# An adaLN attention block on eight cores: weighing of both modulation columns moved, keys and queries in turn, squares folded on VectorE, another order at the last heads

### Which function is being tuned?

```python
mod = silu(c) @ wmod                      # c (4, 512), wmod (512, 6*512)
sa, ca, ga, sb, cb, gb = mod              # six vectors of 512 per batch entry
ga, gb = sign(.) * max(|.|, 0.25)
h = layernorm(x) * (1 + ca) + sa          # x (4, 256, 512)
q, k, v = h @ Wq + bq, h @ Wk + bk, h @ Wv + bv    # each 512 -> 4096
q, k = rms_norm(q) * gq, rms_norm(k) * gk          # over all 4096 columns
attn = softmax(q k^T / sqrt(128))         # 32 heads of 128
x = x + ga * ((attn @ v) @ Wo + bo)
h = layernorm(x) * (1 + cb) + sb
x = x + gb * (h @ W^T + bias + lora(h))   # 8 low-rank terms of rank 16
```

### Which lines change?

For the first modulation, column block 0 is now multiplied wholly on TensorE. For blocks 1 to 3 VectorE weighs both the shift and the scale columns, 256 wide, ScalarE does the first product of blocks 1 and 2, and one multiplication with ones for each half sums them. The last tile of block 3 goes to TensorE directly. The first two heads of keys are issued in five pieces between these sums. The weights of keys and queries come in turn, and TensorE takes keys and queries in turn. All squares of keys and queries are added up on VectorE before TensorE sums them over the partitions. The values of two chunks instead of one go ahead of that sum. For the last heads ScalarE copies the attention output ahead of the exponential, two banks hold the last two outputs, and the last group of values is copied later. In the tail the attention part is added to the last projections on VectorE in place of a multiplication with the identity. The warm-up has 20 multiplications in place of 14.

```diff
-WARM = 14
+WARM = 20
...
-WHOLE_HI = 5
-WEIGH_STEP = [2, 3, 4, 6, 7, 8, 10, 11, 12, 14, 15, 16, 18, 19, 20, 22]
+WEIGH_STEP = [0, 2, 3, 4, 6, 7, 8, 10, 11, 12, 14, 15, 16, 18, 19, 20]
...
-GATE_STEP = 7
-GATE_WORK = (23, 24, 25, 26, 27, 27)
+GATE_STEP = 6
+GATE_WORK = (22, 23, 24, 25, 25, 25)
...
-STREAM_ORDER = [("k", 0), ("q", 0)] + [(j, p) for p in range(1, PAIRS - 1) for j in "qk"] + [("k", PAIRS - 1), ("q", PAIRS - 1)]
+STREAM_ORDER = [(j, p) for p in range(PAIRS) for j in "kq"]
...
-BY_HEAD = (("k", 0), ("k", 1))
+BY_HEAD = (("k", 0), ("k", 1), ("k", 2))
...
+                if i + 2 >= KT:
+                    n = i + 2 - KT
+                    sp.dma_start(first_k[:, n], wk[0, :, n]).then_inc(head_in[0][n], 16)
+            for i in range(1, 3):
...
+            def weigh_first(i):
+                act.wait_ge(mod1_in[i], 16)
+                act.wait_ge(silu_ready, 1)
+                nc.scalar.activation(mod1_acc[:, i - 1], mod_w1[:, i, 0], ACT.Copy, scale=silu[:, 2, 0:1]).then_inc(mod1_first, 1)
+
+            weigh_first(1)
+            weigh_first(2)
             for k in range(KT):
                 affine(k)
-            square_k(0)
             hi_head(2)
+            hi_head(3)
             act.wait_ge(small_in, 16)
-            square_q(0)
-            hi_head(3)
             for p in range(1, PAIRS):
-                if p > 1:
-                    square_k(p - 1)
-                if p + 1 < PAIRS:
-                    square_q(p)
-                if p <= WHOLE_HI:
+                square_q(p - 1)
+                if p == 1:
+                    square_k(0)
+                    hi_head(4)
+                    hi_head(5)
+                elif p + 1 < PAIRS:
                     hi_w(p + 1)
-                if WHOLE_HI <= p and p + 2 < PAIRS:
-                    hi_w(p + 2)
                 if p + 2 == PAIRS:
                     hi_wv(0)
                     hi_wv(1)
-            hi_wv(2)
-            hi_wv(3)
-            hi_wv(4)
-            square_k(PAIRS - 1)
+                if p + 1 == PAIRS:
+                    hi_wv(2)
+                    hi_wv(3)
+                    hi_wv(4)
+                square_k(p)
...
+                if n >= TERMS:
+                    copy_o(n)
...
+            def weigh1(i, k):
+
+                last = i + 1 == KT
+                if k == 0 or (last and k == KT // 2):
+                    dve.wait_ge(mod1_in[i + (k > 0)], 16)
+                if k == 1 and not last:
+                    dve.wait_ge(mod1_first, i)
+                elif k:
+                    dve.wait_ge(mod1_weighed, (KT - 1) * (i - 1) + (k if last else k - 1))
+                if k == 0:
+                    ins = nc.vector.tensor_scalar(mod1_acc[:, i - 1], mod_w1[:, i, 0], silu[:, 2, 0:1], None, ALU.mult)
+                else:
+                    ins = nc.vector.scalar_tensor_tensor(out=mod1_acc[:, i - 1], in0=mod_w1[:, i, k], scalar=silu[:, 2, k:k + 1],
+                                                         in1=mod1_acc[:, i - 1], op0=ALU.mult, op1=ALU.add)
+                ins.then_inc(mod1_weighed, 1)
 
             def split_h(k):
                 dve.wait_ge(h_ready, k + 1)
@@ -544,22 +573,26 @@
                                         ALU.subtract).then_inc(w_lo_done, 2)
 
             def lo_head(n):
+                p, j = divmod(n, 2)
                 dve.wait_ge(w_hi_done, n - 1)
-                nc.vector.tensor_tensor(lo_pair[:, 1, n % 2], raw_pair[:, SLOT["k", 1], n % 2], hi_pair[:, 1, n % 2].bitcast(F32),
+                nc.vector.tensor_tensor(lo_pair[:, p, j], raw_pair[:, SLOT["k", p], j], hi_pair[:, p, j].bitcast(F32),
                                         ALU.subtract).then_inc(w_lo_done, 1)
 
-            weigh_scale(0)
-            weigh_scale(1)
+            weigh1(1, 1)
+            weigh1(1, 2)
+            weigh1(1, 3)
             modulation1(0)
-            weigh_scale(2)
+            weigh1(2, 1)
             modulation1(1)
-            weigh_scale(3)
+            weigh1(2, 2)
+            weigh1(2, 3)
+            weigh1(3, 0)
             modulation1(2)
+            weigh1(3, 1)
+            weigh1(3, 2)
...
+            lo_head(2)
+            lo_head(3)
+            dve.wait_ge(small_in, 16)
+            nc.vector.tensor_tensor(gain[:, :], vec[:, VEC_GQ, :], vec[:, VEC_GK, :], ALU.mult).then_inc(gain_ready, 1)
             bias_k(0)
-            lo_head(2)
             gain_q(0)
-            lo_head(3)
-            for p in range(1, PAIRS):
-                if p > 1:
-                    bias_k(p - 1)
-                if WHOLE_HI < p and p + 1 < PAIRS:
-                    lo_w(p + 1)
-                if p > 2:
-                    add_k(p - 2)
-                if p + 1 < PAIRS:
-                    gain_q(p)
-                if p % 2 and 1 < p < PAIRS - 1:
-                    add_q(p // 2)
-                if p <= WHOLE_HI:
-                    lo_w(p + 1)
-                if p + 2 == PAIRS:
-                    lo_wv(0)
-                    lo_wv(1)
+            lo_head(4)
+            lo_head(5)
+            bias_k(1)
+            for p in range(2, PAIRS - 1):
+                gain_q(p - 1)
+                add_k(p - 1)
+                lo_w(p + 1)
+                bias_k(p)
+                if p % 2 == 0 and p > 2:
+                    add_q(p // 2 - 1)
+            lo_wv(0)
+            lo_wv(1)
+            gain_q(PAIRS - 2)
             add_k(PAIRS - 2)
-            lo_wv(2)
-            dve.wait_ge(k_summed, PAIRS - 2)
-            nc.vector.tensor_tensor(acc_k[:, 0:S], acc_k[:, 0:S], acc_k[:, S:], ALU.add).then_inc(k_summed, 1)
             dve.wait_ge(q_summed, NG - 2)
             nc.vector.tensor_tensor(acc_q[:, 0:S], acc_q[:, 0:S], acc_q[:, S:], ALU.add).then_inc(q_summed, 1)
+            def add_last_q(half):
+                dve.wait_ge(q_squared, H - 2 + 2 * half)
+                dve.wait_ge(q_summed, NG - 1 + half)
+                last_q = squared_q[(NG - 1) % 2][:, half * S:(half + 1) * S]
+                nc.vector.tensor_tensor(acc_q[:, 0:S], acc_q[:, 0:S], last_q, ALU.add).then_inc(q_summed, 1)
+
+            add_last_q(0)
+            lo_wv(2)
             bias_k(PAIRS - 1)
             lo_wv(3)
-            gain_q(PAIRS - 1)
-            lo_wv(4)
+            add_k(PAIRS - 1)
+            dve.wait_ge(k_summed, PAIRS - 1)
+            nc.vector.tensor_tensor(acc_k[:, 0:S], acc_k[:, 0:S], acc_k[:, S:], ALU.add).then_inc(k_summed, 1)
+            add_last_q(1)
...
+            gain_q(PAIRS - 1)
+            lo_wv(4)
...
-                nc.vector.tensor_tensor(part, part, x_bo, ALU.add).then_inc(part_ready, 1)
+                nc.vector.tensor_tensor(x1, part, x_bo, ALU.add).then_inc(part_ready, 1)
...
+            dve.wait_ge(part_ready, 1)
+            for j, cols in enumerate(HALF):
                 dve.wait_ge(x1_mm, j + 1)
-                last = nc.vector.bn_stats(stats[:, j, :], x1_bank[j][:, 0:D // 2])
+                nc.vector.tensor_tensor(x1[:, cols], x1[:, cols], x1_bank[j][:, 0:D // 2], ALU.add).then_inc(x1_ready, 1)
+                dve.wait_ge(x1_ready, j + 1)
+                last = nc.vector.bn_stats(stats[:, j, :], x1[:, cols])
...
-            def shift_columns(i):
+            def first_columns():
+                pe.wait_ge(mod1_in[0], 16)
+                for m in range(2):
+                    for k in range(KT):
+                        last = mm(mod_bank[0][:, m * P:(m + 1) * P], mod_w1[:, 0, k, m * P:(m + 1) * P],
+                                  silu[:, 2, k:k + 1].to_broadcast([P, P]), start=k == 0, stop=k == KT - 1)
+                last.then_inc(mod1_mm, 1)
+
+            def sum1(i):
                 after(pe, mod1_ready, i - 1)
-                for k in range(KT):
-                    if k == 0 or (i + 1 == KT and k == KT // 2):
-                        pe.wait_ge(mod1_in[i + (k > 0)], 16)
-                    mm(mod_bank[i % 2][:, 0:P], mod_w1[:, i, k, 0:P],
-                       silu[:, 2, k:k + 1].to_broadcast([P, P]), start=k == 0, stop=k == KT - 1)
-
-            def sum_scale(i):
-                pe.wait_ge(mod1_weighed, KT * (i + 1))
-                mm(mod_bank[i % 2][:, P:2 * P], scale_acc[:, i], ones[:], start=True, stop=True).then_inc(mod1_mm, 1)
+                pe.wait_ge(mod1_weighed, (KT - 1) * i)
+                for m in range(2):
+                    last = mm(mod_bank[i % 2][:, m * P:(m + 1) * P], mod1_acc[:, i - 1, m * P:(m + 1) * P], ones[:], start=True, stop=True)
+                last.then_inc(mod1_mm, 1)
+
+            last_places = (mod_bank[(KT - 1) % 2][:, 0:P], last_scale_bank[:, 0:P])
+
+            def last_columns():
+                pe.wait_ge(mod1_ready, KT - 2)
+                pe.wait_ge(mod1_in[KT], 16)
+                for m in range(2):
+                    mm(last_places[m], mod_w1[:, KT - 1, KT - 1, m * P:(m + 1) * P], silu[:, 2, KT - 1:KT].to_broadcast([P, P]),
+                       start=True, stop=False)
+
+            def sum_last():
```

(121 more changed lines are left out.)

15 lines of the change are left out of this document (5 added, 10 removed).

### Where does the old version spend its time?

One profiled execution on the slowest core, in us unless ns is written; L12 is line 12 of the kernel. 1 busy time (PEld: TensorE's weight loads), 2 busy tenths in 40 slices (PEclk: granted clock), 3 DMA queues, 4 the chain that ended last, 5 costly groups with the idle time before them and its releaser, 6 DMA issues.

```text
span 214.8 us, 4101 instructions; the slowest of 8 cores (211.6 to 214.8 us)
## 1 busy us (share of the span) xinstructions
PE 206.6 (96%) x1346; PEld 185.9 (87%) x1346; DVE 158.7 (74%) x412; ACT 134.0 (62%) x313; POOL 0.9 (0%) x8
## 2 busy tenths in 40 slices
PE   6499999999999999999999999999999999999995
PEld 6499999999999999998878887888888888876874
DVE  1757657776839878966477988798898889875585
ACT  5013644464416545637698988989989899787430
POOL 1000000000000000000000000000000000000000
PEclk9859999999999999999999999999999999999999
DMA  5999499899998898039485879957968632233001
GB/s 167 282 289 321 145 301 317 262 253 316 223 316 254 238 334 313 3 64 250 180 276 153 187 184 252 292 178 226 294 175 234 247 99 66 85 98 98 3 0 49
DMA packets 17156, 43.08 MB, mean 200 GB/s; under 512 B 2160, under 2 KB 2672, under 8 KB 16496
## 3 DMA queue, kind: packets, MB, share of 16 engines
q1 hardware_dynamic: 16992, 42.82, 66.4%
q10 hardware_dynamic: 144, 0.00, 0.0%
HBM read 42.55 MB, written 0.26 MB: 199 GB/s over the span
## 4 chain that ended last, share of the span: by engine, by line
PE 90%; DMA 4%; DVE 2%; ACT 1%; issue 1%; SPq 0%; DVEq 0%; ACTq 0%
PE bank L871 21%; PE bank L816 20%; PE bank L811 13%; PE bank L915 8%; PE bank L905 7%; PE bank L887 6%; DMA wv_raw<-wmod_early 4%; PE bank L895 3%; PE bank L803 3%; PE bank L838 2%; PE bank L957 1%; PE bank L1013 1%; PE bank L928 1%; PE bank L921 1%; PE bank L827 1%
## 5 line engine op out<-in xcount | busy, mean ns | idle before, releaser
L871 PE MATMUL bank<-w_hi,hcat 128*128 128x512 f32 x128 | 45.1, 434 | 0.1
L816 PE MATMUL bank<-hcat,w_hi 128*128 128x256 f32 x240 | 44.8, 287 | 0.0
L816 PEld LDWEIGHTS bank<-hcat,w_hi 128*128 128x128 f32 x240 | 37.2, 191 | 0.0
L816 PE MATMUL bank<-hcat,w_lo 128*128 128x256 f32 x120 | 33.9, 283 | 0.0
L811 PE MATMUL bank<-h,w_raw 128*128 128x128 f32 x256 | 31.0, 275 | 0.0
L811 PEld LDWEIGHTS bank<-h,w_raw 128*128 128x128 f32 x256 | 30.0, 192 | 0.1
L871 PEld LDWEIGHTS bank<-w_hi,hcat 128*128 128x128 f32 x128 | 23.8, 189 | 4.8 <-issue 0.4
L871 PE MATMUL bank<-w_lo,hcat 128*128 128x512 f32 x64 | 25.3, 395 | 0.0
L407 ACT ACTIVATE work<-work,negmax,rms 128x256 f32<-128x256 f32 x32 | 19.2, 600 | 7.9 <-DVE negmax L649 7.6
L328 ACT ACTIVATE w_hi<-w_raw 128x1024 fp32r<-128x1024 f32 x14 | 14.7, 1058 | 14.4 <-issue 14.4
L816 PEld LDWEIGHTS bank<-hcat,w_lo 128*128 128x128 f32 x120 | 22.9, 191 | 0.0
(11 more groups left out here) (147 smaller groups left out, 336.5 us busy)
## 6 DMA issues: line engine op xcount, KB each, us to landing
w_raw<-wq SPq DMA_DIRECT2D x16, 512.0 KB, 6.1
wv_raw<-wv SPq DMA_DIRECT2D x32, 256.0 KB, 6.7
wo_raw<-wo SPq DMA_DIRECT2D x32, 256.0 KB, 3.8
w_raw<-wk SPq DMA_DIRECT2D x14, 512.0 KB, 6.4
w_raw<-wmod_late SPq DMA_DIRECT2D x4, 1024.0 KB, 7.2
wv_raw<-wmod_early SPq DMA_DIRECT2D x3, 512.0 KB, 9.1
w_raw<-wk SPq DMA_DIRECT2D x4, 256.0 KB, 12.4
w_raw<-w_ffn SPq DMA_DIRECT2D x1, 1024.0 KB, 7.4
```

The source lines that it names most:

```text
L816: last = mm(k_place(n), lhs[:, s, n % 2, k, :], hcat[:, k, rhs], start=k == 0 and i == 0, stop=k == KT - 1 and i == 2)
L871: last = mm(v_bank[t][:, :], hcat[:, k, lhs], rhs[:, s], start=k == 0 and i == 0, stop=k == KT - 1 and i == 2)
```

### What were the times without the change?

| | before |
|---|---|
| median of 3 runs | 217.13 us (216.29 to 217.35) |
| profiled execution, time | 216.63 us |
| its span on the slowest core (core 5) | 214.8 us |
| spans of all cores | 211.6 to 214.8 us |
| mean granted clock, core 5 / the others | 0.984 / 0.999 to 1.000 |
| TensorE busy | 206.6 us (96%) |
| VectorE busy | 158.7 us (74%) |
| ScalarE busy | 134.0 us (62%) |
| DMA traffic | 43.08 MB, 200 GB/s over the span |

### Faster or slower?

Run time went down by 1.4%.

The changed kernel took 214.48 us (median of four runs, 213.74 to 217.38) beside 216.95 us for the kernel before; the ratio is 0.9863, with a 95% interval of 0.9823 to 0.9902. Ratios leave out executions with a die or a core at a lower clock for longer, here the one of 217.38 us.

What follows compares the result with a forecast made beforehand. TensorE, busy for 206.6 of 214.8 us, was taken to set the time where the change acts. Head 1.6, junction 1.5 and tail 0.6 us sum to 3.7 us, from 217.1 to 213.4 us, range 211.8 to 215.4 us.

Steps and rivals of the forecast that it cites:

- the head: From first columns to first keys: modulation multiplications fall from 20 to 16, keys run during VectorE's weighing; 1.6 us saved.
- the junction of keys and values: Squares' sum drops from 12 multiplications to 4, additions go to VectorE: 1.8 us less 0.3 us not covered, leaving 1.5 us.
- the tail: Identity multiplication of 1.13 us and about 0.3 us of wait go, two additions of 0.42 us come; 0.6 us saved.
- the forecast's strongest rival: TensorE waits 2 us for weighed columns, 2 us at the junction; about 217.5 us. Chances: 0.08 within half a per cent, 0.04 slower.
- three quarters: In the head: the share of the first keys' 3.62 us claimed able to run on TensorE while VectorE weighs.
- The warm-up: Ahead of the first columns: the longer warm-up may also keep the clock; no size of its own given.
- the cover I counted on: At the junction: last queries and two value tiles, about 3.2 us, cover VectorE's chain behind the last keys; 0.3 us uncovered.

### Why was the prediction right in direction and too large in size?

**What was said and what came.** The forecast was 213.4 us, 3.7 us less than before, as a sum of 1.6 us in the head, 1.5 us at the junction of keys and values, and 0.6 us in the tail. Measured were 214.48 us beside 216.95 us (ratio 0.9863, 0.9823 to 0.9902), and in a second comparison 214.03 us beside 215.79 us (0.9925, 0.9896 to 0.9954). The time lies in the range of 211.8 to 215.4 us and the direction is right. That the total came this close is partly luck: the head brought nothing and late loads took something back, while the last heads and the tail brought more than was forecast. In the second comparison the gain of 1.8 us is less than half of the forecast one.

**The main cause of the gain** is work taken from TensorE's path behind the keys and queries. With the whole head and the whole stage of keys and queries put back as before, the kernel took 212.59 us beside 215.98 us, a ratio of 0.9851 (0.9814 to 0.9888): nothing is lost by undoing them. In the traces the stretch from the first values to the first transposition of the heads fell from 12.78 to 11.41 us on the median core, and the one from there to the end from 108.7 to 107.2 us, together 2.9 us. How much of the second stretch is the removed identity multiplication and how much the new order of the last heads is read from the traces alone (under the tail below), as no run separates them.

**The head: the step that failed.** I took 1.6 us for a head with fewer multiplications and the first keys run between them. At full clock it gives nothing. The first queries start at 19.2 us on the median core (18.6 us before), and at 18.8 us when only the old head is put back. From the first columns to the first queries the median core took 10.2 us before and 10.5 us after. The multiplications taken out were even priced too low: I took 0.13 us for each of the four, but that is the time of one record, and the profile shows two for each multiplication, so about 1 us went and not 0.5 us. That was eaten up because TensorE now waits for VectorE's 256-wide weighing and for the first keys' weights (1.02, 0.34 and 0.22 us on the slowest core; the forecast's strongest rival had 2 us of waits for the columns, and 2 us at the junction, where 0.15 us came). I had taken the cost of one weighing but had not laid the chain end to end. VectorE used to begin with block 0, at 8.6 to 9.9 us; now it begins with block 1, whose weights reached ScalarE only at 10.18 us, so the first weighing began at 10.72 us and three in a row took until 12.2 us. And only six of the sixteen records of the keys ran ahead of the last weighing, not three quarters. The gain I read off one core, with its first queries at 21.70 us against 18.2 to 19.04 us on the others, was that core's: its first load came 1.3 to 1.8 us later, and its clock was low for 7 us.

**The warm-up: right, but the fall is not gone.** With 20 warm-up multiplications fewer cores lose the clock: 9 of 104, against 21 of 72 with 14 and the same new head. But with 14 and the old head it was 13 of 88 beside them, so the new head's own waits seem to use up much of what the warm-up gives. One core in a run is enough to set the time, and in the profiled execution of the second comparison it was such a core, with its first queries at 21.17 us.

**What I left out: the loads.** I held TensorE to set the stage of keys and queries, as it had been busy through the stage on the core I read. But the DMA engines were busy over 0.9 of that stage as well (265 and 274 GB/s on core 0 before), and key weights can come too late. In the changed kernel TensorE waited 0.3 to 2.6 us for them on every core in the first comparison, and 0.6 and 1.3 us on two cores in the second. The chain behind a wait of 1.16 us leads to a load that landed 13 us after its issue. With half of the query loads left out from pair 3 on (so that those queries are not the reference's), nothing else changed, no wait is left: each core takes 71.60 us from the first queries to the first values in place of 72.1 to 74.7 us in the first comparison, and the kernel 211.93 us beside 215.98 us (0.9824, 0.9792 to 0.9855). The page "HBM Reference" of the Trainium skill, section Specifications (TRN2), gives about 358 GB/s for each core when both cores of a pair stream; here the busy engines moved 251 to 295 GB/s over 20 us on the core shown, below that figure.

How much of the waits comes from the new order of keys ahead of queries, in which TensorE wants each key pair earlier, and how much is the memory's, is not settled. Both leave a trace. In four executions with the new order and all loads, 15 of 32 cores had such a wait after 30 us, up to 2.5 us in one piece; in three with the old order (the kernel before, the same with the junction alone, and the changed kernel with head and stage put back) it was 3 of 24, at most 0.6 us, but 10 of the 24 had one before 30 us, up to 1.3 us in one piece. And the same changed kernel moved 262 GB/s between 40 and 60 us on the mean of the cores in the first comparison and 271 GB/s in the second, where six of eight cores had no wait.

**The junction: right.** Forecast 1.5 us, measured 1.37 us (12.78 to 11.41 us). A third of the multiplications is left, and the additions on VectorE stay covered, with 0.15 us of wait. With this part alone in the kernel before the time was 214.58 us beside 215.79 us (0.9956, 0.992 to 0.9992). There TensorE waits 0.5 to 1.7 us for VectorE's additions on the four cores where the last key weights are split 0.8 to 2.0 us late, and so it does on one core of the changed kernel (1.27 us, 1.1 us late): the cover I counted on is thin.

**The tail: larger than forecast.** Forecast 0.6 us, measured 1.4 us on the median core (108.7 to 107.3 us) and 1.1 us on the slowest. The identity multiplication and its wait went, as forecast, but TensorE reached the end of the last projection 2.2 us earlier, not 1.4 us: no core still waits 0.14 and 0.27 us for the attention output in the last heads, and the rest is put down to the new order there, which no run isolates. Behind it 0.7 us came back on the median core (11.93 to 12.64 us), close to the two additions of 0.42 us I had put there. On the slowest core 1.2 us came back, since VectorE waited 1.71 us for the last projection weights and only then gated them and added up the attention part.

**Why the sum on the whole is smaller.** Behind the first values the median core won about 2.9 us, but it kept only 0.9 us of them in the first comparison (212.6 to 211.7 us): its first queries came 0.6 us later, and the stage of keys and queries took about 1.2 us longer for the late loads. The slowest core won 2.1 us there, since the slowest before had lost 3 us in its head. In the second comparison the median core was at 209.7 us and had kept all of them, but the time is that of the slowest of eight, at 211.6 us. The new head and stage spread the cores: the slowest cores' median span was 212.0 us, against 210.8 us with both put back, on another occasion.

### What carries over to other kernels?

When an engine is busy all through a stage, look at the next resource before counting on time saved ahead of it: where loads are under way nearly all the time, as here, work that wants them earlier can turn into waits. The busy share alone does not tell: one core at 1.00 and 305 GB/s had no wait, and one at 0.97 and 295 GB/s had 2.5 us. With many cores, read each stretch on every core: a gain seen on the slowest core may only be the price of an incident there (here a late load and the lower clock), and a change that brings the typical core 3 us brings less if it spreads the cores. Lay a new chain of an off-path engine end to end with its start, the load it begins with included, not only by the mean of one operation. And count an operation's price in the unit that the profile shows: here one multiplication was two records.

### What did the runs show of the hardware?

Leaving out 13 loads of 256 KB per core (3.4 MB of the 18 MB that a core reads between 20 and 90 us) left no wait of TensorE for weights in that stretch. With all loads in, single loads of 512 KB took up to 13 us from issue to landing there (issued at 59.4, landed at 72.4 us). The DMA engines' busy share tells little of the rate: on core 3 of the changed kernel, between 40 and 80 us, 1 us slices with a busy share of 0.8 or 0.9 moved from 90 to 414 GB/s. The clock fell in the head after short waits of TensorE as well: on one core, after it had stood 0.82 and 1.13 us for columns and weights, four records took 1.06 us in place of 0.61 us from 15.0 us on, and the first queries started at 20.59 us. But waits alone did not decide it: with half of the query loads left out, on one core waits of 1.17 and 1.31 us at 12.4 and 14.4 us left the clock at its full value.
